# FFN output with its residual by a matmul and a ScalarE copy, layernorm epsilon and sign on ScalarE, GpSimd's carried-state additions one input product later

### What does this kernel compute?

```python
h = softmax(catid_time_matrix, axis=1)[x]              # x (2, 2048) int32 -> (2, 2048, 512)
h = h + mamba(layernorm(h), ...)                       # 512 -> 1024 channels -> 512
h = h + ffn(layernorm(h), lut, gate_idx, up_idx, down_idx)

def layernorm(x, eps=1e-05):
    return (x - mean(x)) / sqrt(var(x) + eps)

def step(h, inp):                                      # in mamba: h (2, 1024, 16)
    dt_t, B_t, C_t, u_t = inp
    h = exp(dt_t[..., None] * A) * h + (dt_t * u_t)[..., None] * B_t[:, None, :]
    y_t = sum(h * C_t[:, None, :], axis=-1) + D_param * u_t
    return h, y_t

def ffn(x, lut, gate_idx, up_idx, down_idx):           # 512 -> 1376 -> 512
    gate, up = x @ lut[gate_idx].T, x @ lut[up_idx].T
    return (silu(gate) * up) @ lut[down_idx].T
```

### What does the change do?

1. FFN output: TensorE adds the residual `h2` with one more identity matmul into the bank, and ScalarE copies the bank out, in place of VectorE's addition. Each tile's store keeps its slot.
2. Layernorm: the epsilon addition and the sign of the mean go from VectorE to ScalarE, in ScalarE's slot s+7, and GpSimd's power waits for them in its slot s+8. `bn_stats` has a buffer for each tile.
3. GpSimd issues the addition of the carried state of quad k behind the input product of quad k+1 (before: behind that of quad k).

```diff
@@ -106,7 +106,7 @@
         if k - 1 < NB:
             pieces += [("op", k - 1, tb, n) for tb in range(TBB) for n in range(ET)]
         if k > 1:
-            pieces += [("dn", k - 2, tb, n) for tb in range(TBB) for n in range(OT)]
+            pieces += [("dn", k - 2, tb, n) for tb in range(TBB) for n in range(OT + 1)]
         if k - 1 < NB:
             pieces += [("gu", k - 1, o, n) for o in range(OT) for n in range(4)]
     last, room, at, first = {}, 0.0, 0, {}
@@ -132,11 +132,12 @@
             pool.put(s + 5, "res", c, n)
             dve.put(s + 5, "stats", c, n)
             pool.put(s + 8, "rstd", c, n)
+            act.put(s + 7, "eps", c, n)
             act.put(s + 8, "norm", c, n)
             pe.put(s + 6, "xt", c, n)
             act.put(s + 9, "xnT", c, n)
         elif name == "dn":
-            dve.put(s + 2, "out", c, n)
+            act.put(s + 3, "out", c, n)
             act.put(s + 5, "store", c, n)
         else:
             act.put(s + 3, "tanh", c, n)
@@ -145,7 +146,7 @@
 
 
 PE_PLAN, ACT_PLAN, DVE_PLAN, POOL_PLAN = plan()
-PARTS = {"op": ET, "dn": OT, "gu": 4}
+PARTS = {"op": ET, "dn": OT + 1, "gu": 4}
 SLOTS = max(max(p) for p in (PE_PLAN, ACT_PLAN, DVE_PLAN, POOL_PLAN)) + 1
 
 
@@ -162,7 +163,7 @@
 def banks():
 
     done_with = {"op": when(ACT_PLAN, "h2"), "xt": when(ACT_PLAN, "xnT"), "gu": when(ACT_PLAN, "tanh"),
-                 "dn": when(DVE_PLAN, "out"), "yb": when(ACT_PLAN, "ygc")}
+                 "dn": when(ACT_PLAN, "out"), "yb": when(ACT_PLAN, "ygc")}
     free, owner = list(range(-NF, 0)), [None] * NF
     bank, previous, count = {}, {}, {}
     for at in range(SLOTS):
@@ -287,7 +288,7 @@
         row_i = ra.cut([2], I32)
         rows = ra.cut([4])
         token = ra.cut([NB * TBB], I32)
-        ln = ra.cut([6])
+        lns = [ra.cut([6]) for _ in range(TBB)]
 
 
         rt = Region()
@@ -417,10 +418,9 @@
         filled = sem("bank_filled")
         h2_copied = sem("h2_copied")
         h2_ready = [sem(f"h2_with_residual{tb}") for tb in range(TBB)]
-        stats_part = sem("ln_stats_part")
         stats_ready = sem("ln_stats_ready")
         bn_part = sem("ln_bn_stats_ready")
-        var_ready = sem("ln_variance_ready")
+        eps_added = sem("ln_epsilon_added")
         rstd_part = sem("ln_rstd_part")
         rstd_ready = sem("ln_rstd_ready")
         xn2_ready = sem("xn_ready")
@@ -619,7 +619,7 @@
 
 
             def rstd(c, tb):
-                pool.wait_ge(stats_ready, TBB * c + tb + 1)
+                pool.wait_ge(eps_added, 2 * (TBB * c + tb + 1))
                 nc.gpsimd.tensor_tensor(moments[tb][:, 1:2], moments[tb][:, 1:2], eps_e[:, :], ALU.pow
                                         ).then_inc(rstd_part, 1)
                 pool.wait_ge(rstd_part, TBB * c + tb + 1)
@@ -680,6 +680,8 @@
                 pair = PAIRS * c + pr
                 if q < QP and q % 2 == 0:
                     pool.wait_ge(b_loaded[g], 16 * (c + 1))
+                if at > 0 and not carries(c):
+                    add_carried(at - 1)
                 if q % QP == 0:
                     if carries(c):
                         carry(c, pr)
@@ -695,7 +697,15 @@
                     ins.then_inc(dbu_ready, 1)
                     return
                 ins.then_inc(dbu_product, 1)
-                pool.wait_ge(head_ready, PAIRS * carry_chunk(c) + pr + 1)
+                add_carried(at - 1)
+
+            def add_carried(at):
+
+                c, q = divmod(at, QUADS)
+                if not carries(c):
+                    return
+                e, g = quad(q)
+                pool.wait_ge(head_ready, PAIRS * carry_chunk(c) + q // QP + 1)
                 pool.wait_ge(dbu_product, QUADS * carry_chunk(c) + q + 1)
                 n = NS * e + QN * g
                 first = dbu[at % ND][:, :, 0:1]
@@ -710,6 +720,8 @@
                     if at % QP == 5 and pair < PAIRS * NB:
                         dt_times_u(pair)
                     scan_input(at // QUADS, at % QUADS)
+                elif at == QUADS * NB:
+                    add_carried(at - 1)
                 for name, c, n, piece in jobs(POOL_PLAN, at):
                     if name == "rstd":
                         rstd(c, n)
@@ -882,10 +894,14 @@
                                               xn2t[:, d, :], start=(d == 0), stop=(d == DK - 1))
                 elif name == "dn":
                     o = piece
-                    if n == 0:
-                        pe.wait_ge(mid_ready, OT * c + o + 1)
-                    mm = nc.tensor.matmul(bank, mid[:, o, P * n:P * n + P], ffw[:, 2 * OT + o, :],
-                                          start=(o == 0), stop=(o == OT - 1))
+                    if o == OT:
+                        pe.wait_ge(h2_ready[n], 16 * (c + 1))
+                        mm = nc.tensor.matmul(bank, ident[:], h2[c % 2][:, n, :], start=False, stop=True)
+                    else:
+                        if n == 0:
+                            pe.wait_ge(mid_ready, OT * c + o + 1)
+                        mm = nc.tensor.matmul(bank, mid[:, o, P * n:P * n + P], ffw[:, 2 * OT + o, :],
+                                              start=(o == 0), stop=False)
                 elif name == "yb":
                     pe.wait_ge(yts_ready, PAIRS * c + n + 1)
                     for e in range(2):
@@ -1077,7 +1093,12 @@
                                          scale=tiles[g % 2][:, e, 0, 0:1]).then_inc(head_decay, 1)
 
             def step(name, c, n):
-                if name == "h2":
+                if name == "eps":
+                    act.wait_ge(stats_ready, TBB * c + n + 1)
+                    nc.scalar.activation(moments[n][:, 1:2], moments[n][:, 1:2], ACT.Copy, bias=EPS).then_inc(eps_added, 1)
+                    nc.scalar.activation(moments[n][:, 0:1], moments[n][:, 0:1], ACT.Copy, scale=-1.0
+                                         ).then_inc(eps_added, 1)
+                elif name == "h2":
                     act.wait_ge(filled, FILLED["op", c, n])
                     if c > 1:
                         act.wait_ge(out_stored[n], 16 * (c - 1))
@@ -1119,6 +1140,9 @@
                     for e in range(2):
                         nc.scalar.activation(yts[:, e, :], tiles[g % 2][:, e, 1, :], ACT.Copy,
                                              scale=dpar[:, 2 * n + e:2 * n + e + 1]).then_inc(du_ready, 1)
+                elif name == "out":
+                    act.wait_ge(filled, FILLED["dn", c, n])
+                    nc.scalar.activation(h2[c % 2][:, n, :], shared[BANK["dn", c, n]], ACT.Copy).then_inc(osb_ready, 1)
                 elif name == "store":
                     act.wait_ge(osb_ready, TBB * c + n + 1)
                     at = TB * (c + LAG) + P * n
@@ -1293,20 +1317,12 @@
             def step(name, c, n):
                 if name == "stats":
                     dve.wait_ge(h2_ready[n], 16 * (c + 1))
-                    nc.vector.bn_stats(ln[:, 0:6], h2[c % 2][:, n, :]).then_inc(bn_part, 1)
+                    if c > 0:
+                        dve.wait_ge(stats_ready, TBB * (c - 1) + n + 1)
+                    nc.vector.bn_stats(lns[n], h2[c % 2][:, n, :]).then_inc(bn_part, 1)
 
                     dve.wait_ge(bn_part, TBB * c + n + 1)
-                    nc.vector.bn_aggr(moments[n][:, 0:2], ln[:, 0:6]).then_inc(var_ready, 1)
-                    dve.wait_ge(var_ready, TBB * c + n + 1)
-                    nc.vector.tensor_scalar(moments[n][:, 1:2], moments[n][:, 1:2], EPS, None, ALU.add
-                                            ).then_inc(stats_part, 1)
-                    nc.vector.tensor_scalar(moments[n][:, 0:1], moments[n][:, 0:1], -1.0, None, ALU.mult
-                                            ).then_inc(stats_ready, 1)
-                elif name == "out":
-                    dve.wait_ge(filled, FILLED["dn", c, n])
-                    rows_out = h2[c % 2][:, n, :]
-                    nc.vector.tensor_tensor(rows_out, rows_out, shared[BANK["dn", c, n]], ALU.add
-                                            ).then_inc(osb_ready, 1)
+                    nc.vector.bn_aggr(moments[n][:, 0:2], lns[n]).then_inc(stats_ready, 1)
                 elif name == "fin":
                     dve.wait_ge(hc_used, QUADS * c + QP * (n + 1))
                     dve.wait_ge(silu_z_loaded, 16 * TBB * (c + 1))
```

### What does the profiler show before the change?

How to read it: one execution, slowest core, us unless ns; L and a number is a source line. 1 busy time by engine, 2 the same in 40 slices (tenths; PEclk the granted TensorE clock), 3 DMA queues, 4 the chain that set the end, 5 groups by cost and what they waited for, 6 DMA issues and landing times.

```text
span 2410.1 us, 33907 instructions
## 1 busy us (share of the span) xinstructions
PE 2180.3 (90%) x11323; PEld 1586.7 (66%) x11352; DVE 2209.5 (92%) x1783; ACT 1641.0 (68%) x4349; POOL 1792.9 (74%) x1631
## 2 busy tenths in 40 slices
PE   7999999557998989898989898989898989898999
PEld 3667767445757576767676766666666667676756
DVE  6899898999999999999999999999999999999930
ACT  3778877656767676767676767676777777676722
POOL 0122210778899998999999989899999999999932
PEclk9999999557999999999999999999999999999999
DMA  4334335221222121212131313131313131313000
GB/s 151 109 112 142 103 107 186 87 77 56 84 61 90 52 92 49 93 53 95 46 105 36 106 36 105 36 105 36 108 33 118 35 107 40 101 40 105 18 14 13
DMA packets 90452, 189.15 MB, mean 78 GB/s; under 512 B 12206, under 2 KB 45614, under 8 KB 90278
## 3 DMA queue, kind: packets, MB, share of 16 engines
q1 hardware_dynamic: 76454, 153.44, 19.3%
q0 software_dynamic: 9216, 25.17, 4.5%
q10 hardware_dynamic: 4608, 8.39, 0.9%
HBM read 143.47 MB, written 43.50 MB: 78 GB/s over the span
## 4 chain that ended last, share of the span: by engine, by line
DVE 47%; issue 19%; PE 16%; POOL 13%; ACT 3%; DMA 2%; DVEq 0%; POOLq 0%; SPq 0%; ACTq 0%
DVE psum L1321 35%; POOL work L691 9%; DVE work L1334 6%; PE psum L773 4%; PE psum L869 3%; PE psum L887 2%; PE psum L881 2%; DVE work L1253 1%; DMA work<-token_r,work 1%; DVE work L1244 1%; PE psum L909 1%; POOL work L672 1%; PE psum L800 1%; PE psum L790 1%; POOL work L675 1%
## 5 line engine op out<-in xcount | busy, mean ns | idle before, releaser
L691 POOL TENSOR_TENSOR work<-work 128x1024 f32<-128x1024 f32 x512 | 1227.1, 2401 | 66.6 <-DVE psum L1321 36.2
L1321 DVE TENSOR_TENSOR_SCAN psum<-psum,work 128x1024 f32<-128x1024 f32 x512 | 1171.6, 2288 | 0.0
L1148 ACT ACTIVATE psum<-work,small 128x255 f32<-128x255 f32 x2048 | 845.9, 458 | 0.0
L909 PE MATMUL psum<-ident,work 128*128 128x128 f32 x4096 | 598.1, 294 | 196.3 <-DVE work L1334 195.9
L909 PEld LDWEIGHTS psum<-ident,work 128*128 128x128 f32 x4096 | 500.0, 151 | 381.6 <-DVE work L1334 230.9
L1334 DVE TENSOR_TENSOR work<-psum,work 128x1024 f32<-128x1024 f32 x512 | 625.3, 1221 | 43.4 <-DVE psum L1321 1.9
L881 PE MATMUL psum<-work,ffw 128*128 128x256 f32 x2816 | 651.0, 380 | 0.8 <-ACT work L1093 0.8
L881 PEld LDWEIGHTS psum<-work,ffw 128*128 128x128 f32 x2816 | 517.0, 190 | 67.4 <-issue 6.7
L1064 ACT ACTIVATE small<-psum 128x4 f32<-128x4 f32 x448 | 77.2, 172 | 445.1 <-DVE work L1334 444.0
L887 PE MATMUL psum<-ffw,work 128*128 128x512 f32 x704 | 323.4, 593 | 0.0
L869 PE MATMUL psum<-outw,work 128*128 128x512 f32 x512 | 250.6, 626 | 0.0
(11 more groups left out here) (108 smaller groups left out, 1573.6 us busy)
## 6 DMA issues: line engine op xcount, KB each, us to landing
work<-bc SPq DMA_DIRECT2D x128, 512.0 KB, 4.4
work<-chan SPq DMA_DIRECT2D x64, 512.0 KB, 3.4
chan<-work SPq DMA_DIRECT2D x32, 512.0 KB, 4.6
chan<-work SPq DMA_DIRECT2D x16, 1024.0 KB, 7.6
work<-widx SPq DMA_DIRECT2D x16, 512.0 KB, 4.8
out<-work ACTq DMA_DIRECT2D x32, 256.0 KB, 2.0
ffw<-in_wT SPq DMA_DIRECT2D x2, 2048.0 KB, 11.0
work<-ids_a SPq DMA_DIRECT2D x8, 256.0 KB, 3.6
```

Source lines behind the costliest of these rows:

```text
L691: ins = nc.gpsimd.tensor_tensor(dbu[at % ND], dtu[pair % 2][:, e % 2, :].rearrange("p (a t) -> p a t", a=1).broadcast_to([P, QN, TB]), b_r ...
L909: mm = nc.tensor.matmul(p_yt[:, e % 2, b2, :], hc[at % NG][:, i, P * b2:P * b2 + P], ident[:], is_transpose=True, start=(q % QP == 0 and i ...
L1148: nc.scalar.activation(hq[at % 2][:, i, 1:TB], tiles[pair % 2][:, e % 2, 0, 1:TB], ACT.Exp, scale=a_neg[:, n:n + 1]).then_inc(da_ready, 1)
L1321: nc.vector.tensor_tensor_scan(h, h, dbu[at % ND].rearrange("p i t -> p (i t)"), 0.0, ALU.mult, ALU.add).then_inc(scanned, 1)
```

### How long did it take before?

| | before |
|---|---|
| median of 3 runs | 2410.33 us (2409.25 to 2410.66) |
| profiled execution, own time | 2411.94 us, span 2410.1 us |
| PE busy | 2180.3 us (90%) |
| DVE busy | 2209.5 us (92%) |
| ACT busy | 1641.0 us (68%) |
| POOL busy | 1792.9 us (74%) |
| DVE scan, L1321 (x512) | 2288 ns each |
| DVE times C, L1334 (x512) | 1221 ns each |
| POOL input product, L691 (x512) | 2401 ns each |
| POOL carried-state add, L702 (x448) | 200 ns each, 65.1 us idle before them in all |
| DVE epsilon, L1301 (x18 in 1000 to 2000 us) | 154 ns each |
| POOL busy, 1600 to 2250 us | 600.07 of 650 us |
| DVE busy, 1600 to 2250 us | 632.90 of 650 us |
| PE busy, 1600 to 2250 us | 598.86 of 650 us |

### What was expected?

VectorE was taken to pace the kernel from about 400 us to the last scan, GpSimd nearly as full. The terms gave 2410 - 17 + 22 + 2 + 2 = 2419 us; the forecast was set at 2417 us, range 2390 to 2438.

### Faster or slower?

The edit hardly moved the run time (-0.46%).

The changed kernel takes 2399.87 us (median of 6 runs, 2398.61 to 2400.91) against 2409.29 us of the kernel before on the same chip: ratio 0.9954, 95% interval 0.9945 to 0.9964. The forecast was slower, 2417 us.

The account below looks back on a forecast made before the run.

Parts of the forecast that it names:

- VectorE's relief: VectorE's slots outside the tail: 28 additions at 0.37 us and 30 small pairs at 0.22 us removed, giving back 17 us.
- the wait charged to the deferral: Scans in 14 carrying chunks: inputs released one product later, VectorE waits some 1.6 us a chunk, about 22 us.
- GpSimd's savings: Deferred addition on GpSimd: saves 0.15 to 0.2 us a quad, giving back 1.6 to 2.2 us over about 11 quads.
- four in the tail: Tail behind the last scan: four more matmuls for the FFN output, costing about 2 us.
- The epsilon's later slot: Layernorm: GpSimd's later power step may delay the second residual addition, hence the statistics, for 2 us in all.

### Why was the prediction wrong?

The forecast was 2417 us, slower; measured were 2399.87 us against 2409.29 us, faster by 0.46% (ratio 0.9954). (A quad is the work of one scan, a slot the time from one scan to the next, and a chunk has 32 of them; chunks that carry a state from the one before need a small addition by GpSimd ahead of each scan.) The main cause: VectorE, which paces the kernel, loses work that stood in its slots, about 17.6 us in all, and the deferred addition gives GpSimd the pace to keep its other deadline, the DMA of the residual that VectorE's statistics need. Without the deferral the rest of the change took 1.0017 times the kernel before; with it 0.9954. In the traces the 17.6 us and the 2.7 us of waits for that DMA, which are gone, stand against 6.3 us of new idle time before scans and 1.5 us in the tail: 12.5 us of the 13.3 us between the two profiled executions.

**VectorE's relief: right, in mechanism and size.** The forecast was 17 us, 28 additions at 0.37 us and 30 pairs of small steps at 0.22 us. The slots that held an addition fell from 3.89 to 3.53 us (28 x 0.36 = 10.1 us), those with the two small steps by 0.25 us (4.38 to 4.13 us, 30 x 0.25 = 7.5 us). Busy time alone would have said 18.8 + 8.9 us: an addition recorded with 0.67 us lengthens its slot by 0.36 us. The two small steps, recorded with 0.15 and 0.14 us, start 0.07 us apart. The Trainium skill (Perfetto Trace Analysis, section Optimizing Scalar/DVE Operations) puts the overhead of a VectorE instruction on SBUF at about 60 ns of engine time, and the profiled latency at about twice that, as the write acknowledgement overlaps with the next instruction; these small steps agree.

**The deferral: wrong in sign.** The forecast charged it with 22 us, scans that wait 1.6 us in each of 14 carrying chunks. Measured by itself, in the kernel before, it took 0.9993 times as long and no scan waited; beside the other two parts it gave 0.63%. The step that failed was the wait charged to the deferral: the forecast read the input's spare time one quad off. The scan at 1945.93 of the trace before follows an addition that ends at 1945.91, and the chain of waits joins the two. But the n-th product belongs to the n-th scan; counted so, this scan's input came from the product at 1939.06 and was ready at 1941.76, 4.17 us before its scan. The addition at 1945.71 fed the next scan. Deferred, the input that was ready at 1941.76 would be ready near 1945.8, behind the product that ends at 1945.57 and 0.20 us of addition (an estimate from these rows), which is still ahead of its scan, even before GpSimd's savings count. Over all carrying chunks no input was ready less than 0.8 us before its scan, and that was in the page too: the idle time before the 512 scans was 0.0 us. The chain infers releasers, and here two events met by chance.

**What the deferral gives was left out of the sum as a gain.** GpSimd's pace from one product to the next, with nothing between, went from 2.65 to 2.46 us a quad. The forecast used this only to lessen the wait of scans. But GpSimd has a second deadline: it issues the DMA that adds the residual to the projected rows, and VectorE's statistics need it 4.9 us later. In the kernel before 4.7 to 5.1 us passed between the two for the first tile of 13 of the 16 chunks, and VectorE waited 2.7 us in all from 500 to 2290 us; this deadline and not the scan's input was the tight one. The DMA doesn't wait for the deferred addition, only for GpSimd to get there; in the changed kernel it was issued 7.8 us or more ahead of those statistics in all chunks but the last, and the waits were gone. The Trainium skill (DMA: Bandwidth & Descriptors, section Anatomy of one DMA — SWDGE (gpsimd) path) fits 2.0 us plus bytes over 436e3 for a DMA that GpSimd issues, which would be an estimate of 2.6 us for 256 KB. The rows have 4.9 us for this gather with addition, and the measurement decides.

**The plan's shift: not in the forecast at all.** The additional matmul was priced as four in the tail, 2 us (measured: the tail grew by 1.5 us). Its larger effect is that it counts as a piece of the plan: seven of GpSimd's 11 products for the FFN's middle layer move a slot later, the first among them, while the last does not. Ahead of the first one GpSimd has all the lead that its four buffers allow, so it now waits instead of working: with only the plan shifted, 36.7 instead of 23.4 us for scans that free a buffer and 43.8 instead of 30.9 us for ScalarE's part of these products. When the last of them is done, GpSimd's inputs are ready 0.9 us later relative to their scans (0.8 instead of 1.7 us ahead at quad 5, in the mean), and the residual's DMA is issued 1.0 us later (1.4 instead of 2.4 us ahead of the scan before the statistics, the medians of the chunks). With nothing but this shift the kernel took 1.0093 times as long, 23 us more, with 17.6 us of waits for the residual's DMA; the FFN output moved with the shift took 1.0051, and moved without it 0.9972. So without the deferral the shift costs more (0.79%) than the moved output gives (0.28%). With the deferral beside them the two took 0.9984, so that most of this cost is gone.

**The waits of scans that came.** They are 4.9 us in all, 10 times, not 22 us. All 10 fall on quad 3, where the last products of the middle layer have used up GpSimd's lead; gaps of less than 0.1 us each on quad 4, and on quad 10 behind GpSimd's wait for ScalarE's epsilon, make up most of the 1.4 us of idle time before scans that is left. Such waits come with the shifted plan and not with the deferral: the deferral alone has none, and the plan shifted alone has 3.5 us of them, on quads 4 and 5.

**The epsilon's later slot: right to be cheap.** The forecast allowed 2 us for a later second residual. GpSimd's power step of the layernorm now waits 55.5 us in all for ScalarE, up to 4.3 us at once. Moving epsilon and sign is still worth 0.30%: with them left on VectorE GpSimd waited 86.5 us for the scans that free its buffers, and in the changed kernel 40.3 us, so that most of the new wait takes the place of another one.

What stays open: with only the plan shifted the kernel lost 23 us where the rows of waits explain about 18 us (14.9 us for the DMA and 3.5 us for scans over the kernel before); its profiled execution is 20.2 us longer than that of the kernel before. The changed kernel with the old plan kept wasn't tried, so how much of the shift's cost is left in it stays open too. An estimate is 0.19%, some 5 us: the output moved with the plan kept gives 0.28%, epsilon and sign 0.30% and the deferral alone 0.07%, 0.65% in all if they add up, and 0.46% came.

### What carries over to other kernels?

Before charging a later release, count which product feeds which consumer, and check the idle time before the consumer's whole group: 0.0 us over 512 scans means that none was ever late, whatever the chain of waits joins. An engine that runs ahead may have several deadlines; find the one with the least time to spare (here a DMA issue behind the quads), as pace gained or lost is felt there. Where a program plans the order of work, an added instruction also moves everything that is planned behind it, and that may outweigh the instruction and the work that it replaces: give it no room in the plan, or compare the plans first.

### What did the runs show of the hardware?

A GpSimd instruction that needs the result of the one before it costs more than its own length. Product and dependent addition took 2.65 us a quad; with a product of another quad ahead of the addition, the pair took 2.46 us, 0.19 us less for the same work. The dependent addition starts 2.51 us behind the start of its product (1943.20 and 1945.71), the independent one 2.31 us behind the start of the product ahead of it (1958.77 and 1961.08). The mean length recorded for the addition rose from 200 to 307 ns all the same, and that of the product from 2401 to 2463 ns. In the changed kernel, for a stretch behind a residual DMA, records of both are 0.57 us longer (2.93 us instead of 2.36 us) while their starts stay 2.46 us apart. There the starts are to be read, not the lengths.
